# LSTM inside a fused block: o's sums added in PSUM, i-f and g summed apart, 24 instead of 20 inexact steps, diagonals built by ScalarE

### Which function is being tuned?

```python
def _L0_cond_ref(x, h0, Wx, Wh, b):             # LSTM, D = H = 256, 1024 tokens
    xW = x @ Wx + b
    def step(carry, xw_t):
        prev_h, prev_c = carry
        a = xw_t + prev_h @ Wh
        i, f, o = sigmoid(a[:, :H]), sigmoid(a[:, H:2*H]), sigmoid(a[:, 2*H:3*H])
        g = tanh(a[:, 3*H:])
        next_c = f * prev_c + i * g
        next_h = o * tanh(next_c)
        return (next_h, next_c), next_h
...
x = x + mamba(lstm(x, cond), ...)               # depthwise conv, selective scan
x = x + glu_ffn(adaln_attention_ffn(x, cond), ...)
```

### What was edited?

- 24 of the 56 steps are inexact instead of 20 (32 exact instead of 36).
- In exact steps o's four products (high and low h by high and low weights) go into the same 32 columns of PSUM, by 16 matmuls per half where there were 8, so o has no VectorE reduction and its tanh reads PSUM.
- i-f and g have banks, reductions and tanhs of their own; g's reduction stands between the high and the low part of h on VectorE.
- ScalarE writes o's gate (scaled) a second time, into o's PSUM bank, and VectorE's high part of h reads it there. In inexact steps only that copy is made.
- o's projections (the sums' x @ Wx part) are issued later: behind the wait for h's high part, or behind the i-f-g matmuls in inexact steps.
- The 20 diagonals are made by ScalarE, three behind each of the last evictions of x @ Wx, instead of by GpSimd.
- The 24 small matmuls of another stage's modulation vector are issued one per half step instead of two.

```diff
-ADA_AT = 60
+ADA_AT = 64
 WARM = 40
-CHEAP = 20
+CHEAP = 24
...
                     nc.scalar.activation(xw[:, places(tb), g, :], ps[:, i % RING, :].rearrange("p (l s) -> p l s", l=LB),
                                          ACT.Identity, bias=bias_g[:, g:g + 1],
                                          scale=0.5 if g in HALF else 1.0).then_inc(bank_free, 1)
+                    if i >= BUILD_AT:
+                        if i == BUILD_AT:
+                            act.wait_ge(ident_loaded, 16)
+                            act.wait_ge(prepared, PREPARED)
+                        for n in range((i - BUILD_AT) * BUILDS, min(DIAGONALS, (i - BUILD_AT + 1) * BUILDS)):
+                            diagonals(n).then_inc(built, 1)
+                act.wait_ge(built, DIAGONALS)
                 act.wait_ge(in_loaded, 16 * 2)
                 for k in range(KD):
...
-        BANKS = (("ifg", 0, 3), ("o", 3, 1))
-        pre = s.sb("pre", [P, 4 * KD, SEG])
-        ps = [{n: s.ps(f"ps_{n}{g}", [P, BANK])[:, 0:2 * q * KD * GS].rearrange("p (h q s) -> p h q s", h=2, s=GS)
-               for n, _, q in BANKS} for g in range(2)]
+        SUMMED = (("if", 0, 2), ("g", 2, 1))
+        BANKS = SUMMED + (("o", 3, 1),)
+        pre = s.sb("pre", [P, 3 * KD, SEG])
+        bank = [{n: s.ps(f"ps_{n}{g}", [P, BANK]) for n, _, _ in BANKS} for g in range(2)]
+        exact = [{n: bank[g][n][:, 0:2 * q * KD * GS].rearrange("p (h q s) -> p h q s", h=2, s=GS) for n, _, q in SUMMED}
+                 for g in range(2)]
+        plain = [{"ifg": bank[g]["if"][:, 0:3 * KD * GS].rearrange("p (q s) -> p q s", s=GS),
+                  "o": bank[g]["o"][:, 0:KD * GS].rearrange("p (q s) -> p q s", s=GS)} for g in range(2)]
+        og_p = [bank[g]["o"][:, KD * GS:2 * KD * GS].rearrange("p (k s) -> p k s", s=GS) for g in range(2)]
...
-        names = "pre_ifg pre_o sums_ifg sums_o ifg_gate o_gate prods cell og1 tc h16 hf h kept"
...
-                        ada_column(pe, step - ADA_AT)
+                    if not again and ADA_AT <= step < ADA_AT + 6 * KD * KD:
+                        ada_term(pe, step - ADA_AT)
...
-                    for n, q0, width in BANKS:
-                        if i:
-                            pe.wait_ge(X[("pre_" + n) if i > cheap else (n + "_gate")], i - cheap if i > cheap else i)
-                        for m, part in enumerate(parts):
-                            if i >= cheap or m < 2:
-                                nc.tensor.matmul(ps[g][n][:, 0, :, own], ident_s[:, :], part[:, token, KD * q0:KD * (q0 + width), at],
-                                                 start=m == 0, stop=False, skip_group_check=True)
-                    if i and both(i - 1):
-                        pe.wait_ge(X["h"], 1 + i - max(cheap, 1))
-                    elif i:
+
+                    def projections(out, q0, width):
+
+                        for m, part in enumerate(parts if i >= cheap else parts[:2]):
+                            nc.tensor.matmul(out[:, :, own], ident_s[:, :], part[:, token, KD * q0:KD * (q0 + width), at],
+                                             start=m == 0, stop=False, skip_group_check=True)
+
+                    def short(out, q0, width, v, w, last_term):
+
+                        for q in range(KD * width):
+                            col = (q0 * KD + q) * P
+                            for k in range(KD):
+                                last = nc.tensor.matmul(out[:, q, own], wq[:, w, k, col:col + P], h16[:, u, k, v, seg],
+                                                        start=False, stop=k == KD - 1 and last_term, skip_group_check=True)
+                        return last
+
+                    if i:
+                        pe.wait_ge(*((X["pre_if"], i - cheap) if i > cheap else (X["if_gate"], i)))
+                    if i < cheap:
+                        projections(plain[g]["ifg"], 0, 3)
+                    else:
+                        projections(exact[g]["if"][:, 0], 0, 2)
+                        if i > cheap:
+                            pe.wait_ge(X["pre_g"], i - cheap)
+                        projections(exact[g]["g"][:, 0], 2, 1)
+                    if i:
                         pe.wait_ge(X["h16"], i)
                     elif again:
                         pe.wait_ge(shifted, 6)
                     else:
                         pe.wait_ge(init, 2)
-                    for n, q0, width in BANKS:
-                        for q in range(KD * width):
-                            col = (q0 * KD + q) * P
-                            for k in range(KD):
-                                if i < cheap:
-                                    last = nc.tensor.matmul(ps[g][n][:, 0, q, own], wq[:, 0, k, col:col + P], h16[:, u, k, 0, seg],
-                                                            start=False, stop=k == KD - 1, skip_group_check=True)
-                                else:
+                    if i >= cheap:
+                        projections(plain[g]["o"], 3, 1)
+                    if i and both(i - 1):
+                        pe.wait_ge(X["h"], 1 + i - max(cheap, 1))
+                    if i < cheap:
+                        short(plain[g]["ifg"], 0, 3, 0, 0, True).then_inc(X["sums_if"], 1)
+                        projections(plain[g]["o"], 3, 1)
+                        short(plain[g]["o"], 3, 1, 0, 0, True).then_inc(X["sums_o"], 1)
+                    else:
+                        for n, q0, width in SUMMED:
+                            for q in range(KD * width):
+                                col = (q0 * KD + q) * P
+                                for k in range(KD):
                                     for w in range(2):
-                                        last = nc.tensor.matmul(ps[g][n][:, :, q, own], wq[:, w, k, col:col + P],
+                                        last = nc.tensor.matmul(exact[g][n][:, :, q, own], wq[:, w, k, col:col + P],
                                                                 h16[:, u, k, :, seg], start=False,
                                                                 stop=k == KD - 1 and w == 1, skip_group_check=True)
-                        last.then_inc(X["sums_" + n], 1)
+                            last.then_inc(X["sums_" + n], 1)
+                        for v in range(2):
+                            for w in range(2):
+                                last = short(plain[g]["o"], 3, 1, v, w, v == 1 and w == 1)
+                        last.then_inc(X["sums_o"], 1)
...
-                    source = {n: pre[:, KD * q0:KD * (q0 + q), seg] if i >= cheap else ps[g][n][:, 0, :, own] for n, q0, q in BANKS}
-                    ready = {n: (X["pre_" + n], i + 1 - cheap) if i >= cheap else (X["sums_" + n], i + 1) for n, _, _ in BANKS}
-                    act.wait_ge(*ready["ifg"])
-                    nc.scalar.activation(gates[:, u, 0:3, :, seg], source["ifg"].rearrange("p (q k) s -> p q k s", k=KD),
-                                         ACT.Tanh, scale=unscale).then_inc(X["ifg_gate"], 1)
-                    act.wait_ge(*ready["o"])
+                    if i < cheap:
+                        act.wait_ge(X["sums_if"], i + 1)
+                        nc.scalar.activation(gates[:, u, 0:3, :, seg], plain[g]["ifg"][:, :, own].rearrange("p (q k) s -> p q k s", k=KD),
+                                             ACT.Tanh, scale=unscale).then_inc(X["if_gate"], 1)
+                    else:
+                        act.wait_ge(X["pre_if"], i + 1 - cheap)
+                        nc.scalar.activation(gates[:, u, 0:2, :, seg], pre[:, 0:2 * KD, seg].rearrange("p (q k) s -> p q k s", k=KD),
+                                             ACT.Tanh, scale=unscale).then_inc(X["if_gate"], 1)
+                        act.wait_ge(X["pre_g"], i + 1 - cheap)
+                        nc.scalar.activation(gates[:, u, 2, :, seg], pre[:, 2 * KD:3 * KD, seg], ACT.Tanh,
+                                             scale=unscale).then_inc(X["g_gate"], 1)
+                    act.wait_ge(X["sums_o"], i + 1)
                     if i:
-                        act.wait_ge(X["og1"], i)
-                    nc.scalar.activation(og[:, :, seg], source["o"], ACT.Tanh, scale=unscale).then_inc(X["o_gate"], 1)
+                        act.wait_ge(X["ogp"], i)
+                        if both(i - 1):
+                            act.wait_ge(X["og1"], i - max(cheap - 1, 0))
+                    nc.scalar.activation(og[:, :, seg], plain[g]["o"][:, :, own], ACT.Tanh, scale=unscale).then_inc(X["o_gate"], 1)
                     if n:
                         keep(act, *halves[n - 1], not again)
                     act.wait_ge(X["o_gate"], i + 1)
+                    if both(i):
+                        if i > max(cheap - 1, 0):
+                            act.wait_ge(X["hf"], i - max(cheap - 1, 0))
+                        nc.scalar.activation(og1[:, :, seg], og[:, :, seg], ACT.Copy, scale=HALF, bias=HALF).then_inc(X["og1"], 1)
```

(94 more changed lines are left out.)

### Where does the old version spend its time?

One profiled execution on the slowest core, in us unless ns is written; L12 is line 12 of the kernel. 1 busy time (PEld: TensorE's weight loads), 2 busy tenths in 40 slices (PEclk: granted clock), 3 DMA queues, 4 the chain that ended last, 5 costly groups with the idle time before them and its releaser, 6 DMA issues. The chain is left out here.

```text
span 799.8 us, 15225 instructions; the slowest of 8 cores (789.6 to 799.8 us)
## 1 busy us (share of the span) xinstructions
PE 603.4 (75%) x5475; PEld 368.4 (46%) x5484; DVE 584.1 (73%) x1157; ACT 391.2 (49%) x978; POOL 248.5 (31%) x281
## 2 busy tenths in 40 slices
PE   5958878977757979997857878768674883272998
PEld 2547767876743423342213433226533222171887
DVE  3965587878773899899997989996666295524633
ACT  2357655555542636455742435442435875423432
POOL 1650011111110047655764657662013000000432
PEclk9967799999997978887866989999795695595999
DMA  8220000000000000000000000000279300000000
GB/s 226 74 81 2 2 4 3 3 3 3 3 3 4 1 0 0 1 0 0 0 1 1 0 0 1 0 0 1 80 238 328 134 1 1 0 0 2 2 2 14
DMA packets 12917, 24.42 MB, mean 31 GB/s; under 512 B 3232, under 2 KB 7840, under 8 KB 12832
## 3 DMA queue, kind: packets, MB, share of 16 engines
q1 hardware_dynamic: 12832, 23.34, 9.4%
HBM read 23.07 MB, written 0.26 MB: 29 GB/s over the span
## 5 line engine op out<-in xcount | busy, mean ns | idle before, releaser
L973 POOL TENSOR_TENSOR hc<-hh,cb 128x512 f32<-128x512 f32 x126 | 164.1, 1319 | 143.7 <-DVE hh L1097 129.8
L850 PE MATMUL ps_y<-hc,ident 128*128 128x512 f32 x256 | 152.9, 702 | 25.4 <-POOL hc L973 22.6
L951 ACT ACTIVATE ps_a<-dt,a_neg 128x512 f32<-128x512 f32 x128 | 88.3, 691 | 112.1 <-DVE hh L1097 111.7
L850 PEld LDWEIGHTS ps_y<-hc,ident 128*128 128x128 f32 x256 | 51.5, 217 | 96.2 <-POOL hc L973 69.0
L370 PE MATMUL ps_ifg<-h,wq 128*128 128x64 f16 (+2 forms) x1728 | 63.6, 194 | 27.2 <-DVE h L451 27.0
L1071 DVE TENSOR_TENSOR bx<-uu,ps_r 128x2048 f32<-128x2048 f32 x32 | 72.7, 2272 | 10.7 <-issue 9.3
L1097 DVE TENSOR_TENSOR_SCAN hh<-ps_a,state,bx 128x512 f32<-128x512 f32 x64 | 77.7, 1265 | 2.8 <-ACT ps_a L951 2.6
L1097 DVE TENSOR_TENSOR_SCAN hh<-ps_a,bx 128x512 f32<-128x512 f32 x64 | 74.8, 1205 | 2.5 <-ACT ps_a L951 2.3
L421 POOL TENSOR_TENSOR hf<-og,tc 128x62 f32<-128x62 f32 (+2 forms) x74 | 23.7, 320 | 161.7 <-ACT tc L405 98.7
L370 PEld LDWEIGHTS ps_ifg<-h,wq 128*128 128x128 f16 x1728 | 55.0, 99 | 35.7 <-DVE h L451 34.2
L435 DVE TENSOR_REDUCE pre<-ps_ifg 128x186 f32<-128x372 f32 (+2 forms) x72 | 39.9, 553 | 23.4 <-PE ps_ifg L370 23.4
(11 more groups left out here) (361 smaller groups left out, 1260.2 us busy)
## 6 DMA issues: line engine op xcount, KB each, us to landing
g_h<-in_h1T SPq DMA_DIRECT2D x1, 4096.0 KB, 27.2
g_h<-in_h2T SPq DMA_DIRECT2D x1, 4096.0 KB, 37.5
w_f<-in_w_f SPq DMA_DIRECT2D x2, 1024.0 KB, 8.3
w_ada<-in_w_ada SPq DMA_DIRECT2D x1, 1536.0 KB, 6.0
xT<-in_xT SPq DMA_DIRECT2D x2, 512.0 KB, 8.0
wx<-in_Wx SPq DMA_DIRECT2D x2, 512.0 KB, 9.3
wh<-in_Wh SPq DMA_DIRECT2D x1, 1024.0 KB, 10.1
w_in<-in_w_in SPq DMA_DIRECT2D x1, 1024.0 KB, 7.5
```

Of the source, the lines that this page charges most:

```text
L850: nc.tensor.matmul(ps_y[:, c, :], ident[:, :], hc[:, c, :], start=False, stop=n == DS - 1, skip_group_check=True).then_inc(S["y"], 1)
L951: nc.scalar.activation(ps_a[:, i % 2, :], dt[:, j, c, :], ACT.Exp, scale=a_neg[:, c, n:n + 1]).then_inc(S["ab"], 1)
L973: nc.gpsimd.tensor_tensor(hc[:, c, :], hh[:, r % 2, c, :], cb[:, r % 3, :], ALU.mult).then_inc(S["hc"], 1)
```

### How long did it take before?

| what | value |
|---|---|
| time, median of 3 runs | 800.73 us (800.71 to 805.54) |
| profiled execution | 801.62 us |
| its span on the slowest core | 799.8 us (cores: 789.6 to 799.8) |
| TensorE busy, share of the span | 603.4 us, 75% |
| VectorE busy | 584.1 us, 73% |
| ScalarE busy | 391.2 us, 49% |
| GpSimd busy | 248.5 us, 31% |

### What was predicted before the run?

The prediction took short dependent LSTM operations to set the pace, with no engine at its limit, exact steps paced by TensorE and VectorE alternating: 800.7 - 6.3 - 10 - 3 = 781 us, range 773 to 789.

### Did it help?

The kernel now needs 2.5% less time.

The changed kernel takes 780.2 us (median of 5 runs, 778.8 to 792.66) where the kernel before takes 800.73 us; the ratio is 0.9746, with a 95% interval of 0.9718 to 0.9774. In the longest execution, 792.66 us, the cores of one die show a lower granted TensorE clock and longer spans, and the ratio leaves it out. The profiled execution took 778.8 us, its span on the slowest core (core 0) is 776.9 us.

A forecast was written before the change was run, and what follows sets the result against it.

The forecast's parts named there:

- four steps made inexact: LSTM recurrence: four steps turn from exact, 3.81 us, to inexact, 2.23 us each, saving 6.3 us.
- 32 shorter exact steps: LSTM exact steps: from 3.81 to about 3.5 us, 0.3 us saved in each of 32, about 10 us.
- earlier start of the recurrence: End of the input stage: with the diagonals in ScalarE's gaps, the recurrence starts about 3 us sooner.
- a loop of TensorE and VectorE: Exact half steps: matmuls, reduction, both parts of h, next half's matmuls; to fall from 1.92 to about 1.55 us.
- the step's own recurrence: Exact step: sum, gates, cell, tanh, h, matmuls, with g's separate sum and tanh; then binds at about 3.5 us.
- its way to the other side: Exact step grows to 4.4 us, 19 us lost against 9 saved, about 811 us; slower by over 1%: chance 0.02.
- the feared queue of ScalarE ahead of tanh(c): Exact step: ScalarE's two extra operations and TensorE's eight extra matmuls per half queue ahead of tanh(c); step 4.4 us.

### Why was the prediction right, and what its sum left out?

The forecast was 781 us, in a range of 773 to 789, from three savings: 6.3 us for four steps made inexact, 10 us for 32 shorter exact steps, 3 us for an earlier start of the recurrence. Measured: 780.2 us against 800.73, ratio 0.9746 (0.9718 to 0.9774).

**The main cause.** Of the 20.5 us, 8.7 come from the exact step, which went from 3.83 to 3.56 us in 32 steps: the i-f reduction waits for 16 matmuls instead of 24 and reads two thirds of the columns, and with i, f and g joined again the step went back to 3.84 us. Another 6.3 us come from the four steps that cost 3.83 us each and now cost 2.23 to 2.24; about 4 us come from the recurrence's earlier start, 46.7 us instead of 50.9. These are medians over the cores of the two profiles. Some 2 us more lie in untouched code behind the recurrence (563.1 and 561.0 us) and are not the change's: in the profile before, TensorE was granted 0.81 of its 2.4 GHz on six of the eight cores for 66 to 122 us there, after the change on none; the other two cores of the kernel before took 562 and 556 us, the changed kernel's eight 556 to 563.

**How much of the hit is luck.** The exact steps saved 1.3 us less than forecast and the earlier start 1.2 us more, and 2 us came from a clock that the forecast doesn't speak of. That the sum came within 1 us of the measured time is better than its terms.

**Four steps exchanged: right.** The prediction took 3.81 and 2.23 us per step from the trace; the medians over the cores are 3.83 and 2.243. With 20 inexact steps in the changed kernel, the recurrence took 172.8 and 172.9 us instead of 167.5 on the two cores whose TensorE ran at its full clock: 5.3 to 5.4 us, the price of the exchange at the shorter exact step.

**What paces the exact step: right in kind.** Before, a loop of TensorE and VectorE set the pace: the matmuls of one half, their reduction, both parts of the other half's h, and with these the other half's matmuls, 1.92 us per half step. The prediction said that it would fall to about 1.55 us, and that the step's own recurrence, with g's separate sum and tanh in it, would then bind at about 3.5 us, a figure for which it gave no sum. The changed kernel's trace shows a half step of 1.76 us, and the chain tanh(c), GpSimd's product, low part of h, matmuls, i-f sum, g's sum, g's tanh, products, cell adds up to 3.52 us without a gap. With g's tanh taken from the step before, so that it no longer stood in that chain, the step fell to 3.34 us and VectorE waited 0.32 us for the matmuls again: a chain through g had been the limit, and the loop is the next one, at 1.67 us and not 1.55. The term was mis-sized by 0.12 us there, and the saving by 1.3 us (8.7 instead of 10). What the prediction didn't name is a second chain of the same length, across the halves: tanh(c), high part, the other half's g sum, g's tanh, products, cell, tanh(c), 1.76 us. Taking g's tanh from the step before removes it from both. Without the second copy of o's gate the second chain accounts for the whole step, 1.98 and 1.76 us in two half steps running, that is 3.74; which of the two binds in the changed kernel itself stays open, since in its rows both come to 1.76 us per half step.

**Where the saving comes from: incomplete.** The prediction derived it from 16 matmuls instead of 24 ahead of a smaller reduction, that is from parting i-f and g, and counted ScalarE's extra operations and o's extra matmuls only as costs, in its way to the other side. The runs show that the parting needs o's sums in PSUM and the second copy of o's gate. With i-f and g parted but o's sums still added by VectorE, the step was 3.76 us, a quarter of the gain: o's tanh then starts 0.45 us behind the low part of h instead of 0.17, and pushes tanh(c), which comes behind it in ScalarE's order, back by 0.11 us. With o's sums in PSUM and i, f and g together, the step was 3.84 us, no gain at all. And without the second copy of o's gate, the step was 3.73 to 3.75 us at the full clock where the changed kernel takes 3.55 to 3.56: the high part of h then reads the same two tiles of SBUF as GpSimd's product, at the same time, and in one half step that product takes 0.37 us instead of 0.32, in the next the high part 0.39 instead of 0.22, which delays g's sum by 0.17. In the kernel before, the 0.56 us reduction kept them apart, GpSimd's product ending at 160.70 and the high part beginning at 160.76:

```profile
160.38 0.32 POOL L421 TENSOR_TENSOR hf<-og,tc 128x62 f32<-128x62 f32 x1 [1.57 <-ACT og L403]
...
160.76 0.21 DVE L443 TENSOR_TENSOR h<-og,tc 128x62 f16<-128x62 f32 x1
```

So the feared queue of ScalarE ahead of tanh(c) is real, but appears where o's tanh has to wait for a reduction; in the changed kernel ScalarE is idle for 0.17 us before tanh(c). What o's later projections and the spreading of the 24 small matmuls are worth was not run apart.

**The start of the recurrence: right, under-sized.** 3 us were forecast, from GpSimd being the last to finish and VectorE waiting 3.36 us for it. It was about 4: with the diagonals back on GpSimd the recurrence started at 50.7 us instead of some 46.7. The difference is VectorE, which is the last to finish now and got faster: it is done at 45.9 us instead of 47.6, and a pair of its operations took 2.68 us beside GpSimd's diagonals and takes 2.40 us without them. The Trainium skill, "SBUF — State Buffer", section "Who interferes with whom", says that a VectorE instruction with two SBUF inputs contends with a GpSimd instruction that reads SBUF, and one with at most one SBUF input, outside VectorE's two-port modes, does not. This case agrees twice: VectorE's subtractions of two SBUF tiles took 1.42 instead of 1.22 us beside the diagonals, and a high part with one operand in PSUM leaves GpSimd's product at 318 ns where one with both in SBUF stretches it to 370 in the median.

**o's extra matmuls cost no time at the full clock.** Sixteen matmuls of 32 columns took 0.40 us from the first start to the next instruction (161.19 to 161.59), 25 ns each, against 30 ns for 64 columns (16 in 160.48 to 160.96); they run behind g's, off the chain, and the next i-f matmuls start 0.28 us after the low part of h, as in the kernel before (161.01 to 161.29). The Trainium skill, "TensorE: Matmul & The Clock Gate", section "Wait — 56ns, not 53.3ns?", gives about 25 ns as the least spacing of matmuls however narrow they are; the trace agrees. Where TensorE was granted 0.81, with 20 inexact steps in the changed kernel, it was busy for 69.3 of 70 us; that its matmuls cost nothing there isn't shown.

### What carries over to other kernels?

In a recurrence whose engines all have slack, write the chain of one step as a sum of start-to-start times, and beside it the loop in which two engines alternate over the halves; the longer one paces, and a change is worth no more than the distance to the other. Look for chains that cross the halves by an engine's order, too: here one of 1.76 us per half step lay beside the step's own of 3.52. Splitting a reduction so that its first part can start earlier only pays if everything else that joins the chain, an in-order engine's other work and a neighbour's memory accesses, is moved out of the new meeting points too; here parting the sums while VectorE still added o's was worth a quarter of the gain, and o's sums in PSUM alone nothing. Work that another engine can do in its gaps may be worth more than its own length where it also slowed a neighbour.

### What did the runs show of the hardware that was not expected?

TensorE's granted clock had a third value beside its two levels of 1.2 and 2.4 GHz: 0.81 of 2.4 GHz, held for up to 97 us at a stretch. On the second chip, with 20 inexact steps, six cores were granted it from 110 to 180 us, while TensorE was busy for 69.3 of the 70 us, and all of the 2.4 GHz from 182 to 220 us, where it was busy for 35 of 38. Two cores of the same chip, of a die whose other two had 0.81, were granted all of it from 110 to 220 us, with TensorE busy for 67.7 and 67.8 us of the first 70. The lower clock stretched the exact step from 3.54 to 3.67 us. In the input stage, from 20 to 45 us, the same six cores were granted 0.81 and TensorE was busy without a gap, and the recurrence began at 49.6 to 51.7 us there, even with the diagonals on ScalarE, against 48.1 and 47.0 us on the other two. What made the grant fall or rise, no run shows.
